# Sending expert 1's first weights ahead of second weights, moving casts by one step, and splitting a norm's power by tile

**Profile.** How to read it: one execution, slowest core, us unless ns; L and a number is a source line. 1 busy time by engine, 2 the same in 40 slices (tenths; PEclk the granted TensorE clock), 3 DMA queues, 4 the chain that set the end, 5 groups by cost and what they waited for, 6 DMA issues and landing times.

```text
span 125.0 us, 2576 instructions; the slowest of 8 cores (123.8 to 125.0 us)
## 1 busy us (share of the span) xinstructions
PE 116.7 (93%) x886; PEld 109.3 (87%) x886; DVE 88.1 (71%) x294; ACT 75.9 (61%) x189; POOL 42.2 (34%) x69
## 2 busy tenths in 40 slices
PE   6998799999999999999997999999999997999980
PEld 6996699999999999988995978789898996999970
DVE  0087366436998899848759989899998886886022
ACT  4443676675663789756963958777583913873330
POOL 6032577661943610025635333240513061000011
PEclk9999999999999999999999999999999999999999
DMA  3899999634899995000000000000000000000001
GB/s 108 168 328 309 311 339 238 228 124 140 271 275 302 317 317 200 0 0 3 5 3 0 0 0 3 0 5 0 3 0 0 5 0 0 0 0 5 0 0 42
DMA packets 2463, 12.65 MB, mean 101 GB/s; under 512 B 273, under 2 KB 657, under 8 KB 2194
## 3 DMA queue, kind: packets, MB, share of 16 engines
q1 hardware_dynamic: 2450, 12.49, 32.7%
HBM read 12.36 MB, written 0.13 MB: 100 GB/s over the span
## 4 chain that ended last, share of the span: by engine, by line
PE 77%; DMA 8%; DVE 5%; issue 2%; ACT 2%; SPq 2%; POOL 1%; POOLq 0%
PE bank L469 12%; PE bank L368 10%; PE bank L373 9%; PE bank L369 9%; DMA expert<-in_expert 8%; PE bank L610 4%; PE bank L641 3%; PE bank L617 3%; PE bank L585 3%; PE bank L378 2%; PE bank L666 2%; PE bank L362 2%; PE bank L694 2%; PE bank L700 1%; PE bank L667 1%
## 5 line engine op out<-in xcount | busy, mean ns | idle before, releaser
L356 POOL TENSOR_TENSOR rs<-mv,minus_half 128x1 f32<-128x1 f32 (+1 forms) x18 | 10.3, 583 | 51.6 <-DVE mv L332 51.6
L1114 DVE SCALAR_TENSOR_TENSOR p<-bank,router,g 128x256 f32<-128x256 f32 x32 | 15.3, 480 | 10.8 <-ACT g L823 8.8
L1335 POOL TENSOR_TENSOR w1lo<-expert,w1hi 128x512 fp32r<-128x512 f32 x14 | 17.7, 1287 | 14.0 <-ACT w1hi L769 14.0
L823 ACT ACTIVATE g<-bank,router 128x256 f32<-128x256 f32 x32 | 15.1, 474 | 12.1 <-PE bank L373 11.3
L368 PE MATMUL bank<-x1hi,w1hi 128*128 128x256 f32 x60 | 19.6, 326 | 0.9 <-ACT g L823 0.9
L469 PE MATMUL bank<-expert,p 128*128 128x128 f32 x128 | 19.3, 275 | 0.0
L373 PE MATMUL bank<-x1lo,w1hi 128*128 128x256 f32 x64 | 17.6, 283 | 0.0
L469 PEld LDWEIGHTS bank<-expert,p 128*128 128x128 f32 x128 | 17.0, 191 | 0.1
L369 PE MATMUL bank<-x1hi,w1lo 128*128 128x256 f32 x60 | 16.9, 282 | 0.0
L378 PE MATMUL bank<-mean_of 128*128 128x128 f32 (+1 forms) x100 | 15.0, 297 | 1.0 <-POOL st L1317 1.0
L378 PEld LDWEIGHTS bank<-mean_of 128*128 128x128 f32 x100 | 14.0, 214 | 1.0 <-POOL st L1317 1.0
(11 more groups left out here) (212 smaller groups left out, 287.4 us busy)
## 6 DMA issues: line engine op xcount, KB each, us to landing
expert<-in_expert SPq DMA_DIRECT2D x7, 768.0 KB, 10.2
tern<-in_tern SPq DMA_DIRECT2D x1, 2816.0 KB, 19.5
att_w<-in_att_w SPq DMA_DIRECT2D x1, 1536.0 KB, 11.0
late<-in_late SPq DMA_DIRECT2D x1, 887.5 KB, 16.5
expert<-in_expert SPq DMA_DIRECT2D x1, 512.0 KB, 6.7
first<-in_first SPq DMA_DIRECT2D x1, 256.0 KB, 3.3
second<-in_second SPq DMA_DIRECT2D x1, 256.0 KB, 3.2
expert<-in_expert SPq DMA_DIRECT2D x1, 256.0 KB, 7.6
```

The lines of the kernel that those rows point to most:

```text
L356: nc.gpsimd.tensor_tensor(rs[:, t:t + n], mv[:, 1, t:t + n], minus_half[:, 0:n], ALU.pow).then_inc(steps.sem, 1)
L823: nc.scalar.activation(g[:, s % 2, :], gate_bank[s % 2][:, 0:N], ACT.Gelu_apprx_tanh, bias=router[:, at:at + 1]).then_inc(moe_gelu, 1)
L1114: nc.vector.scalar_tensor_tensor(out=p[:, e % 2, j, :], in0=up_bank[s % 2][:, 0:N], scalar=router[:, at:at + 1], in1=g[:, s % 2, :], op0=A ...
L1335: nc.gpsimd.tensor_tensor(w1lo[:, e % W1SETS, half], expert[:, e % SLOTS, EXPERT["w1"]][:, half], w1hi[:, e % W1SETS, half].bitcast(F32), ...
```

**Old kernel.**

| what | value |
|---|---|
| time, median of 3 | 126.32 us (126.11 to 126.78) |
| the profiled execution's own time | 126.74 us |
| its span on the slowest core (core 2) | 125.0 us |
| spans of all cores | 123.8 (core 1) to 125.0 us |
| TensorE (PE) busy | 116.7 us (93%) |
| VectorE (DVE), ScalarE (ACT), GpSimd (POOL) busy | 88.1, 75.9, 42.2 us |
| chain that ended last, shares by engine | PE 77%, DMA 8%, DVE 5%, ACT 2% |
| GB/s by slices of 3.125 us, the first eight | 108, 168, 328, 309, 311, 339, 238, 228 |

**Reference program.**

```python
# layer 0, attention
Q = l2norm(x @ W_q.T); K = l2norm(x @ W_k.T); V = x @ W_v.T
x = layernorm(x + Q * sum(K * V, axis=tokens) / tokens)
# layer 0, experts: every expert is computed for every token
h = gelu(layernorm(x @ Wr1 + br1) * ln_scale + ln_bias)
mask = weights of the two largest of softmax(h @ Wr2 + br2), 0 elsewhere
for e in range(8):
    x1, x2 = split(x @ W1[e] + b1[e])
    out += ((x1 * gelu(x2)) @ W2[e] + b2[e]) * mask[e]
x = layernorm(x + out)
```

**Change tried.** Four things. Expert 1 is no longer sent in one piece: its first weights go ahead of the second weights of experts 0 and 1, each with a semaphore of its own. The cast of expert 1's up half moves from before the first GELU to behind it, and the casts of later experts each move one step later. The norm of k is clipped and raised to the power -1/2 for each tile by itself, and tile 0's product with v stands ahead of the clip of q's norm. q is copied out of PSUM by ScalarE without its norm, which VectorE applies in the instruction that multiplies with the mean.

```diff
@@ -255,7 +255,7 @@
         first_got, second_got, router_got = sem("first_got"), sem("second_got"), sem("router_got")
         expert_got = [sem(f"expert_got{e}") for e in range(E)]
-        first_w2_got = sem("first_w2_got")
+        w2_got = [sem(f"w2_got{e}") for e in range(2)]
         tern_got, late_got, att_got, rows_got = sem("tern_got"), sem("late_got"), sem("att_got"), sem("rows_got")
         out_put = sem("out_put")
         w3_scaled = sem("w3_scaled")
@@ -266,10 +266,10 @@
         q_scaled, q_biased = sem("q_scaled"), sem("q_biased")
         kv_scaled, kv_biased, kv_made, kv_kept = sem("kv_scaled"), sem("kv_biased"), sem("kv_made"), sem("kv_kept")
         mix_pe = Steps(sem("mix_pe"), ("k", T), ("q", T), ("v", T), ("mean", 1), ("T", T))
-        mix_act = Steps(sem("mix_act"), ("k2", T), ("k", T), ("q2", T), ("x1hi", T), ("x1F", T))
-        mix_vec = Steps(sem("mix_vec"), ("clipk", 1), ("clipq", 1), ("kv", T), ("q", T),
+        mix_act = Steps(sem("mix_act"), ("k2", T), ("k", T), ("q2", T), ("q", T), ("x1hi", T), ("x1F", T))
+        mix_vec = Steps(sem("mix_vec"), ("clipk", T), ("kv0", 1), ("clipq", 1), ("kv1", 1),
                         *norm_steps(before=("gated", "sum")), ("x1lo", T))
-        mix_pool = Steps(sem("mix_pool"), ("rk", 1), ("rq", 1), ("rstd", 1))
+        mix_pool = Steps(sem("mix_pool"), ("rk", T), ("rq", 1), ("rstd", 1))
         w1_hi, w1_lo, first_lo, one_row = sem("w1_hi"), sem("w1_lo"), sem("first_lo"), sem("one_row")
         route_pe = Steps(sem("route_pe"), ("h", 1), ("hT", 1), ("logit", 1), ("wT", 1), ("b2", 1))
         route_act = Steps(sem("route_act"), ("gelu", 1), ("lead", 1), ("wT", 1))
@@ -413,8 +413,10 @@
             sp.dma_start(second[:], a["second"]).then_inc(second_got, 16)
             sp.dma_start(expert[:, 0, EXPERT["w1"]], a["expert"][0][:, EXPERT["w1"]]).then_inc(expert_got[0], 16)
             sp.dma_start(router[:], a["router"]).then_inc(router_got, 16)
-            sp.dma_start(expert[:, 0, EXPERT["w2"]], a["expert"][0][:, EXPERT["w2"]]).then_inc(first_w2_got, 16)
-            for e in range(1, E):
+            sp.dma_start(expert[:, 1, EXPERT["w1"]], a["expert"][1][:, EXPERT["w1"]]).then_inc(expert_got[1], 16)
+            for e in range(2):
+                sp.dma_start(expert[:, e, EXPERT["w2"]], a["expert"][e][:, EXPERT["w2"]]).then_inc(w2_got[e], 16)
+            for e in range(2, E):
                 if e == SLOTS:
                     sp.dma_start(rows[:], a["rows"]).then_inc(rows_got, 16)
                     sp.dma_start(late[:], a["late"]).then_inc(late_got, 16)
@@ -447,7 +449,7 @@
             stay_warm(up_bank[1], 2, P // 4)
             for t in range(T):
-                pe.wait_ge(mix_vec.sem, mix_vec.after("kv", t))
+                pe.wait_ge(mix_vec.sem, mix_vec.after(f"kv{t}"))
                 mm = nc.tensor.matmul(mean_bank[:, 0:D], mean_of[:], kv_t[:, t, :], start=(t == 0), stop=(t == T - 1))
             mm.then_inc(mix_pe.sem, 1)
             stay_warm(up_bank[1], 12)
@@ -460,8 +462,8 @@
                     pe.wait_ge(moe_acc, T * (ADDED.index(FREED[e]) + 1))
                 if s == FC * (E - 1):
                     pe.wait_ge(route_vec.sem, route_vec.after("acc"))
-                if s == 0:
-                    pe.wait_ge(first_w2_got, 16)
+                if j == 0 and e < 2:
+                    pe.wait_ge(w2_got[e], 16)
                 pe.wait_ge(moe_p, s + 1)
                 at = EXPERT["w2"].start + j * D
                 apart = e == E - 1
@@ -759,6 +761,8 @@
                 if name == "k":
                     for t in range(T):
                         nc.scalar.copy(k_sb[:, t, :], k0_bank[t][:, 0:D]).then_inc(mix_act.sem, 1)
+            for t in range(T):
+                nc.scalar.copy(q_t[:, t, :], q0_bank[t][:, 0:D]).then_inc(mix_act.sem, 1)
             def split_w1(e, part):
@@ -777,7 +781,6 @@
                 act.wait_ge(mix_vec.sem, mix_vec.after("x1lo", t))
                 nc.scalar.copy(x1F[:, tile(t)], x1_bank[t][:, tile(t)]).then_inc(mix_act.sem, 1)
             split_w1(1, 0)
-            split_w1(1, 1)
             def route_gelu():
                 act.wait_ge(route_pe.sem, route_pe.after("hT"))
@@ -822,8 +825,12 @@
                 at = ROUTER["e_b1"].start + e * 2 * FC + FC + j
                 nc.scalar.activation(g[:, s % 2, :], gate_bank[s % 2][:, 0:N], ACT.Gelu_apprx_tanh,
                                      bias=router[:, at:at + 1]).then_inc(moe_gelu, 1)
-                if e + 2 < E and j >= 2:
-                    split_w1(e + 2, j - 2)
+                if s == 0:
+                    split_w1(1, 1)
+                elif j == 3 and e + 2 < E:
+                    split_w1(e + 2, 0)
+                elif j == 0 and e + 1 < E:
+                    split_w1(e + 1, 1)
                 if s in aside:
                     aside[s]()
@@ -947,26 +954,32 @@
             nc.vector.memset(hT[R:R + 1, :], 1.0).then_inc(one_row, 1)
             m = mix_vec
-            for n, name in enumerate(("k2", "q2")):
-
-                dve.wait_ge(mix_act.sem, mix_act.after(name, T - 1))
-                nc.vector.tensor_scalar(ssq[:, n, :], ssq[:, n, :], 1e-24, None, ALU.max).then_inc(m.sem, 1)
-            dve.wait_ge(mix_pool.sem, mix_pool.after("rk"))
-            for t in range(T):
+            def clipped(v):
+
+                return nc.vector.tensor_scalar(v, v, 1e-24, None, ALU.max).then_inc(m.sem, 1)
+
+            def k_by_v(t):
+                dve.wait_ge(mix_pool.sem, mix_pool.after("rk", t))
                 dve.wait_ge(mix_act.sem, mix_act.after("k", t))
                 dve.wait_ge(mix_pe.sem, mix_pe.after("v", t))
                 nc.vector.scalar_tensor_tensor(out=kv_t[:, t, :], in0=v0_bank[t][:, 0:D], scalar=rn[:, 0, t:t + 1], in1=k_sb[:, t, :],
                                                op0=ALU.mult, op1=ALU.mult).then_inc(m.sem, 1)
+
+            for t in range(T):
+                dve.wait_ge(mix_act.sem, mix_act.after("k2", t))
+                clipped(ssq[:, 0, t:t + 1])
+            k_by_v(0)
+            dve.wait_ge(mix_act.sem, mix_act.after("q2", T - 1))
+            clipped(ssq[:, 1, :])
+            k_by_v(1)
             dve.wait_ge(mix_pool.sem, mix_pool.after("rq"))
-            for t in range(T):
-
-                nc.vector.tensor_scalar(q_t[:, t, :], q0_bank[t][:, 0:D], rn[:, 1, t:t + 1], None, ALU.mult).then_inc(m.sem, 1)
             dve.wait_ge(mix_pe.sem, mix_pe.after("mean"))
             sums = [sum_t[:, t, :] for t in range(T)]
             def gated(t):
-                dve.wait_ge(m.sem, m.after("q", t))
-                nc.vector.tensor_tensor(sums[t], q_t[:, t, :], mean_bank[:, 0:D], ALU.mult).then_inc(m.sem, 1)
+                dve.wait_ge(mix_act.sem, mix_act.after("q", t))
+                nc.vector.scalar_tensor_tensor(out=sums[t], in0=q_t[:, t, :], scalar=rn[:, 1, t:t + 1], in1=mean_bank[:, 0:D],
+                                               op0=ALU.mult, op1=ALU.mult).then_inc(m.sem, 1)
             def with_x(t):
                 dve.wait_ge(m.sem, m.after(f"gated{t}"))
@@ -1324,9 +1337,11 @@
             pool.wait_ge(set_pool.sem, set_pool.after("half"))
-            for n, name in enumerate(("clipk", "clipq")):
-                pool.wait_ge(mix_vec.sem, mix_vec.after(name))
-                nc.gpsimd.tensor_tensor(rn[:, n, :], ssq[:, n, :], minus_half[:, 0:T], ALU.pow).then_inc(mix_pool.sem, 1)
+            for t in range(T):
+                pool.wait_ge(mix_vec.sem, mix_vec.after("clipk", t))
+                nc.gpsimd.tensor_tensor(rn[:, 0, t:t + 1], ssq[:, 0, t:t + 1], minus_half[:, 0:1], ALU.pow).then_inc(mix_pool.sem, 1)
+            pool.wait_ge(mix_vec.sem, mix_vec.after("clipq"))
+            nc.gpsimd.tensor_tensor(rn[:, 1, :], ssq[:, 1, :], minus_half[:, 0:T], ALU.pow).then_inc(mix_pool.sem, 1)
             def split_w1(e, part):
```

**Estimate beforehand.** TensorE was taken to bound the kernel (116.7 of 125.0 us), its unbroken run through the experts beginning late. The terms summed to about 1.2 us on the slowest core, taken as 1.1 us: 125.2 us, range 124.6 to 125.8.

**Outcome.** New time over old: 0.9932, so faster.

The changed kernel takes 125.66 us (125.47 to 125.85, 6 runs), the kernel before 126.56 us in the same set of 6: the ratio is 0.9932, with a 95% interval of 0.9909 to 0.9955. That is 0.90 us, and it can be anything from 0.57 to 1.15 us. In the profiled executions it is 126.74 and 125.64 us, with spans of 125.0 and 123.9 us, both on core 2.

What follows compares the result with a forecast made beforehand.

Steps and rivals of the forecast that it cites:

- the norm part: Ahead of the experts: kv of tile 0 starts earlier, the fused gate costs more on VectorE; counted as 0.15 us saved.
- the start of step 2: On TensorE in the experts: step 2 starts once the router product ends, 13.87 instead of 14.79 us, 0.92 us gained.
- the late transfer of expert 1: Ahead of the first GELU: expert 1 lands at 13.20 us; ScalarE idles from 12.37 us until then, delaying step 2.
- the forecast 11.6: Transfers: expert 1's first weights, sent ahead of 512 KB of second weights, land near 11.6 us, before ScalarE wants them.
- core 1 had its weights in time: Core 1's casts follow the copy without a gap; only the moved cast and norm changes help, 0.5 to 0.7 us.
- step 2's second half: Step 2's up product on TensorE no longer waits for p behind the late GELU, 0.17 us.
- the earlier start: Norms of k and q: the product of k and v for tile 0 starts 0.2 to 0.3 us before 6.81.
- the fused pair's longer time: On VectorE: the fused gate, applying q's norm while multiplying with the mean, costs about 0.1 us more.
- the later steps would keep the gain: Later expert steps run back to back on TensorE and release later transfers, so the gain should stay to the end.
- The feared wait of a later cast for expert 2: Behind the fourth GELU: expert 2's cast waits for its transfer on late cores, undoing the gain, ending near 126.4 us.
- The gain of 1.1 us that was forecast: Whole kernel: time follows the slowest, late-landing cores' sum of about 1.2 us, less a little: 1.1 us.

**Why the prediction held, and which terms were off.**

The prediction was 125.2 us, with a range of 124.6 to 125.8; 125.66 us was measured, 0.90 us below the kernel before. The range and the direction held, the range with 0.14 us to spare. Of its terms, the norm part's saved nothing that shows, and that of the start of step 2 was too small. On the slowest core the first product with second weights came 1.28 us earlier, where the terms add up to 1.24 us: that they agree so well is partly luck, as these two misses, 0.14 us too much and 0.18 us too little, nearly cancel.

**The main cause.** ScalarE takes its work in order, and the first GELU of the experts stood behind two casts of expert 1's weights, which on six of eight cores also waited for their transfer; TensorE's unbroken run through the experts could begin only behind that GELU. The change takes both away. With the new transfer order alone the kernel took 126.08 us against 126.84 (ratio 0.9953, 0.9931 to 0.9976); with the later casts alone it took 126.08 us as well (0.995, 0.9922 to 0.9979); with both and without the norm part 125.56 us (0.9917, 0.9887 to 0.9947), about the sum. By the ratios each half is worth about 0.6 us alone, and which of them is the larger stays open. What differs is where they act. From the first transpose of x1 to the first product with second weights, the cores took 4.03 to 5.00 us before, 4.02 to 4.03 on all of them with the transfer order alone, and 3.70 to 3.72 with both. The transfer order removes what the late cores lost, 0.97 us on the latest; the later casts remove 0.32 us where the weights are in time and 0.52 us where they are late, but leave the wait (that time is the wait plus 4.13 us before, and plus 3.60 to 3.61 us with the later casts alone).

**That the late transfer of expert 1 held the start: right.** On the slowest core it landed at 13.20 us, 0.8 us after ScalarE was free for it. With expert 1 sent behind 1,536 KB more, ScalarE waited 3.47 us on one core, step 2 began 3.37 us later there than after the change, and the kernel took 131.41 us against 126.77 for the kernel before. Later steps do not make up for a late start. Sent first, expert 1's first weights landed at 10.42 us on the slowest core, earlier than the forecast 11.6, which gained nothing more, as ScalarE came to them only at 12.25 us.

**That core 1 had its weights in time, and would gain 0.5 to 0.7 us: the reading was wrong, the size came out by luck.** On core 1 the first cast of expert 1 began at 12.00 us, 0.13 us behind the recorded end of the copy of x1 ahead of it, where on the two cores that did not wait it began 0.10 us ahead of that end; expert 1 had landed on core 1 at 11.98 us. The time from the first transpose of x1 to the first product with second weights fell there from 4.26 to 3.72 us, but 0.23 us of that was the wait; on the two cores without one the change saved 0.32 and 0.34 us. The moved cast of 0.61 us is worth no more there because step 2 then stands behind TensorE's own router product, as its row without idle time shows.

**That step 2 would start 0.92 us earlier: right in mechanism, too small.** It started 1.11 us earlier on the slowest core (13.68 for 14.79 us). The term was read from the recorded end of the router product, 13.87 us; but step 2's first product now starts at 13.68, ahead of the recorded end of the product before it (13.31 + 0.56). A start-to-start distance is the safer reading: 1.47 us before, 0.37 after. The Trainium skill, page "Perfetto Trace Analysis", section "Summary: the profiler window per engine type", says that the end recorded for TensorE is an estimate; these rows agree, overlapping by 0.19 us.

**That step 2's second half no longer waits 0.17 us for p: right.** From the start of step 2 to the first product with second weights it took 1.05 us before on core 2 and 0.88 after.

**That the norm part saves 0.15 us: wrong, it saved nothing that shows.** On the slowest core the product of k and v did start 0.13 us earlier (6.68 for 6.81 us), and the product of q with the mean 0.15 us earlier (7.99 for 8.14), but that pair of instructions, which now applies q's norm too, takes 0.61 us for 0.48, and the next sum starts at 8.52 for 8.53 and the transpose of x1 at 10.84 for 10.85. The step that failed is the size of the earlier start, forecast as 0.2 to 0.3 us for the product of k and v and measured as 0.13; the fused pair's longer time, forecast as about 0.1 us and measured as 0.13, uses it up. These are instructions of TensorE, after the change and on the same core, from its timeline (the product of x with v's weights, and the matmul that makes the mean of k times v):

```profile
6.01 0.75 PE L448 MATMUL bank<-first 128*128 128x128 f32 x4
...
7.09 0.81 PE L453 MATMUL bank<-kv_t,mean_of 128*128 128x128 f32 x4
```

of GpSimd:

```profile
5.63 1.08 POOL L1342 TENSOR_TENSOR rn<-ssq,minus_half 128x1 f32<-128x1 f32 x2 [3.08 <-DVE ssq L959]
7.19 0.70 POOL L1344 TENSOR_TENSOR rn<-ssq,minus_half 128x2 f32<-128x2 f32 x1 [0.48 <-DVE ssq L959]
```

and of VectorE:

```profile
6.68 0.35 DVE L965 SCALAR_TENSOR_TENSOR kv_t<-bank,rn,hF 128x128 f32<-128x128 f32 x1 [0.77 <-ACT p L759]
6.95 0.16 DVE L959 TENSOR_SCALAR ssq<-ssq 128x2 f32<-128x2 f32 x1
7.01 0.34 DVE L965 SCALAR_TENSOR_TENSOR kv_t<-bank,rn,hF 128x128 f32<-128x128 f32 x1
7.99 0.61 DVE L981 SCALAR_TENSOR_TENSOR sum_t<-q_t,rn,bank 128x128 f32<-128x128 f32 x2 [0.64 <-POOL rn L1344]
```

k's first power was done at 6.18 us, but its product with v began at 6.68: on this core and five others it began 0.14 to 0.15 us after the recorded end of the first tile's product with v's weights (6.54 us here). So these rows show that product, and no longer the norm, as what set the start; on the other two cores, where it came early, k's power did. The power of q's norm did come later, at 7.89 us for 7.58, as its clip stands behind k's first tile; but no row shows that it held the fused pair. On all eight cores the pair began 0.09 to 0.10 us after the recorded end of the matmul that makes the mean (7.90 us here), and 0.10 to 0.30 us after that power. Without the norm part the transpose of x1 came as early (6.46 us after the first product with x on the mean of the cores, against 6.45 with it).

**That the later steps would keep the gain: right.** On core 2 it is 36.90 us before and 37.02 after from the first product with second weights to the end of the experts; both values stand on other cores of either kernel, so the 0.12 us between them is not the change's. The feared wait of a later cast for expert 2 did not come: on core 2 the cast starts at 15.94 us behind its GELU, with no transfer ahead of it, and on the other cores no row shows one either. With the new transfer order alone one core's cast of expert 2 did wait 1.13 us for its transfer, and its experts took 36.88 us all the same.

**Why 125.66 and not 125.2 us.** The gain of 1.1 us that was forecast is the gain between the two profiled executions (126.74 and 125.64 us). The prediction took it from 126.32 us, the median of three runs; in six runs that median is 126.56, and the execution whose rows were read was slower than either. The size of a landing delay read from one execution is that execution's.

**What to carry to other kernels.**

Ahead of a long run that one engine bounds, look for what the first instruction of the run waits for through another engine's queue: work for a later step that stands ahead of it costs up to its length there (here 0.32 to 0.52 us of a cast of 0.61 us), and a wait for a transfer is added to that. Send what is needed first on the queue first, in pieces of what is needed, and put the cast for a later step behind the work of the present one. Splitting a small operation by tile pays only if the last piece comes earlier, so count the fixed part of each piece, and look which input of the next instruction comes last.

**What the runs showed of the hardware.**

The power of a 128x1 tile on GpSimd took 0.554 us and that of a 128x2 tile 0.702. The second column cost 0.148 us, so about 0.4 us of either is fixed (an estimate from these two), and k's two tiles take 1.08 us as two instructions and 0.70 as one.

With the same queue and order, expert 1 was there for its cast by 12.00 us on core 1 and at 13.22 on core 2, in one execution of the kernel before. The cast on core 3 of the same kernel started at 12.45 with no wait. In the execution with the later casts alone, where the order of the transfers is the same, core 2's cast started at 12.26 us with no wait and core 3's at 14.40 after a wait of 2.17. A transfer's landing is a spread over cores and runs, and the slowest core's time takes its late end.

In the kernel that sent expert 1 behind 1,536 KB more, TensorE, after idling 3.0 us for the late transfer, was granted 1.00 of its clock while idle, 0.77 in the 1.5 us in which it resumed, 0.50 and 0.59 in the next two stretches of 1.5 us, then 1.00 again. 0.50 is the lower of its two levels, 1.2 GHz for 2.4. With the later casts alone, core 3 idled 1.7 us for the same transfer: it was granted 0.99 in the 1.5 us in which it resumed, then 0.50 for 3 us, and its experts took 38.48 us where the other cores' took 36.88 to 37.02. The idle time of 0.92 us before the change left it at 1.00. The Trainium skill, page "TensorE: Matmul & The Clock Gate", section "What's actually happening", says that the lower clock is the default and that activity releases the engine from it; the return to 1.00 after the engine had run again agrees, while the drop showed only after it had resumed. On the core with these rows (core 4) step 2 began 3.37 us later than after the change and the experts ended 4.99 us later; the 1.6 us between the two fall to these stretches, in which TensorE shows no idle time.
